# Values and projections of an attention loop as pairs of 64-row half matmuls

## What was changed

Each matmul of the values, of the key, query and value projections and of most output projections, inside the attention loop, is cut along its contraction into two matmuls of 64 rows. Two such halves of different outputs stand next to each other: rows 0-63 for one, rows 64-127 for the other, into two PSUM banks. A second pass does the other halves ("swapped"), once the first pass is complete by a semaphore. For the values the two outputs are the two heads; for the fills they are two neighbouring units, which now take both banks together as a "set". A key or query set has four phases of 8 half matmuls, a set of values or outputs two phases of 16. The swapped half of some batches' values is put behind the next batch's first scores (`owed`), and the second scores of a batch now stand behind it. `MORE` and `LESS` are chosen anew. The fills ahead of the loop, the small norm and bias units and the last quarter of the output projection keep 128 rows.

```diff
-MORE = [3, 5, 11, 20, 22, 30]
-LESS = [0, 7, 13, 17, 25, 29, 31, 33]
+def row_pieces(p, v_units):
+    out = []
+    v_sets = [(("v",) + v_units[0][1:2] + (v_units[i][2],), v_units[i + 1]) for i in range(0, len(v_units), 2)]
+    kq_sets = [(("k", p, g), ("k", p, g + 1)) for g in range(0, 8, 2)] + \
+              [(("q", p, g), ("q", p, g + 1)) for g in range(0, NJ, 2)]
+    for i, s in enumerate(kq_sets):
+        out += [[(s, ph)] for ph in range(4)]
+        if v_sets:
+            v = v_sets.pop(0)
+            out += [[(v, 0)], [(v, 1)]]
+        elif i % 2:
+            out.append([])
+        if i % 2:
+            out[-1].append((("n", p, i // 2), None))
+    rest = [[(v, ph)] for v in v_sets for ph in range(2)] or [[]]
+    rest[min(1, len(rest) - 1)].append((("b", p, 0), None))
+    return out + rest
+MORE = [1, 3, 10, 15, 20, 27]
+LESS = [7, 12, 22, 25, 31, 33]
 FIRST = pair_pieces(0, [("v", 0, c) for c in range(NT)])
 FILL = [[] for _ in range(NBATCH)]
 for _p in range(NP - 1):
     _v = [("v", _p // 2 + 1, c) for c in range(16 * (_p % 2), 16 * (_p % 2) + 16)] if _p < 6 else []
-    _pieces = pair_pieces(_p + 1, _v)
+    _pieces = row_pieces(_p + 1, _v)
     _slots = sorted(list(range(PB)) + MORE) if _v else [b for b in range(PB) if b not in LESS]
     for _b, _piece in zip(_slots, _pieces, strict=True):
         FILL[PB * _p + _b] += _piece
-for _q, _at in ((0, 7), (1, 15), (2, 24)):
-    for _e in range(EC if _q < 2 else EC - 3):
-        FILL[PB * (NP - 1) + _at + _e].append((("o", _q, _e), None))
-LATE = [(("o", 2, _e), None) for _e in range(EC - 3, EC)]
+for _q, _at, _n in ((0, 7, 4), (1, 15, 4), (2, 25, 2)):
+    for _i in range(2 * _n):
+        FILL[PB * (NP - 1) + _at + _i].append(((("o", _q, _i // 2 * 2), ("o", _q, _i // 2 * 2 + 1)), _i % 2))
+LATE = [(("o", 2, _e), None) for _e in range(4, EC)]
 END = [(("o", 3, _e), None) for _e in range(EC)]
-UNIT = {}
+def phases(s):
+    return 4 if s[0][0] in ("k", "q") else 2
+def is_set(unit):
+    return isinstance(unit[0], tuple)
+UNIT, HALF = {}, {}
 for _piece in FIRST + FILL + [LATE, END]:
     for _u, _half in _piece:
-        if _half in (None, 1):
+        if is_set(_u):
+            HALF.setdefault(_u, len(HALF) + 1)
+            if _half == phases(_u) - 1:
+                UNIT[_u[0]] = len(UNIT)
+                UNIT[_u[1]] = len(UNIT)
+        elif _half in (None, 1):
             UNIT[_u] = len(UNIT)
...
+                def fill_set(pair, ph):
+                    ua, ub = pair
+                    n = UNIT[ua]
+                    swapped, part = divmod(ph, phases(pair) // 2)
+                    chunks = range(4 * part, 4 * part + 4) if phases(pair) == 4 else range(EC)
+                    if ph == 0:
+                        tensor.wait_ge(fill_read, n)
+                        if ua[0] in ("k", "q"):
+                            tensor.wait_ge(wqk_landed, 16 * (ua[1] + 1))
+                        elif ua[0] == "v":
+                            tensor.wait_ge(wv_landed[ua[1] % 2], 16 * (ua[1] // 2 + 1))
+                        else:
+                            tensor.wait_ge(wo_landed, 16)
+                            tensor.wait_ge(ao_done, NJ * (NP - 1) + ua[1] + 1)
+                    def half_of(unit, bank, c, rows):
+                        first, last = c == 0 and not swapped, c == EC - 1 and bool(swapped)
+                        if unit[0] in ("k", "q"):
+                            _, _, g = unit
+                            col = (0 if unit[0] == "k" else E) + c * 128
+                            return tensor.matmul(bank[:], wqk[rows, col:col + 128], xn_group(g)[rows, c, :],
+                                                 start=first, stop=last)
+                        if unit[0] == "v":
+                            _, duo, t = unit
+                            return tensor.matmul(bank[:, 0:256], xn_tile(t)[rows, c, :],
+                                                 wv[duo % 2][rows, c * 256:(c + 1) * 256], start=first, stop=last)
+                        _, q, ec = unit
+                        return tensor.matmul(bank[:], wo[rows, c, ec * 128:(ec + 1) * 128],
+                                             ao[rows, c, q * 512:(q + 1) * 512], start=first, stop=last)
+                    if ph == phases(pair) // 2:
+                        tensor.wait_ge(fill_half, HALF[pair])
+                    low, high = slice(0, 64), slice(64, 128)
+                    for c in chunks:
+                        ma = half_of(ua, pf[n % 2], c, high if swapped else low)
+                        mb = half_of(ub, pf[(n + 1) % 2], c, low if swapped else high)
+                    if ph == phases(pair) // 2 - 1:
+                        mb.then_inc(fill_half, 1)
+                    if ph == phases(pair) - 1:
+                        ma.then_inc(fill_full, 1)
+                        mb.then_inc(fill_full, 1)
                 def scores(k):
                     p, j, i, pieces = STEP[k]
                     if i == 0 and j == 0:
@@ -542,45 +619,110 @@
                                                start=True, stop=True)
                     mm.then_inc(sc_done, 1)
-                def values(k):
+                issued = [0, 0]
+                def values(k, swapped):
                     p, j, i, pieces = STEP[k]
-                    if is_first(k):
-                        if j == 0:
-                            tensor.wait_ge(fill_read, v_ready(p))
-                            tensor.wait_ge(ones_set, min(4, 2 * (p // 2) + 2))
-                        if block_of(k) >= 1:
-                            tensor.wait_ge(av_read, 2 * block_of(k))
-                    tensor.wait_ge(exp_done, k + 1)
-                    if masks_of(k):
-                        tensor.wait_ge(masked, MASKED_BY[k])
+                    if not swapped:
+                        if is_first(k):
+                            if j == 0:
+                                tensor.wait_ge(fill_read, v_ready(p))
+                                tensor.wait_ge(ones_set, min(4, 2 * (p // 2) + 2))
+                            if block_of(k) >= 1:
+                                tensor.wait_ge(av_read, 2 * block_of(k))
+                        if issued[1]:
+                            tensor.wait_ge(av_done, issued[1])
+                        tensor.wait_ge(exp_done, k + 1)
+                        if masks_of(k):
+                            tensor.wait_ge(masked, MASKED_BY[k])
+                    else:
+                        tensor.wait_ge(av_half, issued[0])
+                    issued[1 if swapped else 0] += 1
                     for piece in pieces:
                         slot, q0, w, c0, _ = piece
                         for hd in range(2):
+                            low = hd == (1 if swapped else 0)
+                            keys = slice(0, 64) if low else slice(64, 128)
                             mm = tensor.matmul(av[hd][:, q0:q0 + w],
-                                               vv[p % 4][:, slot, hd * 64:hd * 64 + 128],
-                                               ex[k % 4][:, hd * 512 + c0:hd * 512 + c0 + w],
-                                               start=is_first(k), stop=is_last(k) and piece is pieces[-1])
-                    mm.then_inc(av_done, 1)
+                                               vv[p % 4][keys, slot, hd * 64:hd * 64 + 128],
+                                               ex[k % 4][keys, hd * 512 + c0:hd * 512 + c0 + w],
+                                               start=is_first(k) and not swapped,
+                                               stop=swapped and is_last(k) and piece is pieces[-1])
+                    mm.then_inc(av_done if swapped else av_half, 1)
+                def fills(pieces):
+                    for unit, half in pieces:
+                        if is_set(unit):
+                            fill_set(unit, half)
+                        else:
+                            fill(unit, half)
                 for piece in FIRST:
-                    for unit, half in piece:
-                        fill(unit, half)
+                    fills(piece)
+                owed = []
                 for b in range(NBATCH):
+                    sets = [x for x in FILL[b] if is_set(x[0])]
+                    k0, k1 = 2 * b - 2, 2 * b - 1
                     scores(2 * b)
-                    scores(2 * b + 1)
-                    early = b >= 1 and is_last(2 * b - 2)
-                    if early:
-                        values(2 * b - 2)
-                    for unit, half in FILL[b]:
-                        fill(unit, half)
-                    if b >= 1:
-                        if not early:
-                            values(2 * b - 2)
-                        values(2 * b - 1)
-                values(NSTEP - 2)
-                values(NSTEP - 1)
-                for unit, half in LATE + END:
-                    fill(unit, half)
+                    if b == 0:
+                        scores(1)
```

(99 more changed lines are left out.)

## What the kernel has to compute

```python
xn = layernorm(x)                          # x: (4, 4096, 1024)
q = heads(xn @ Wq) + pos                   # 16 heads of 64
k = heads(xn @ Wk) + pos
v = heads(xn @ Wv)
scores = einsum('bhqd,bhkd->bhqk', q, k) / 32, causal
s = concat(softmax(scores) @ v) @ Wo
g = silu(down(silu(xn @ Wg.T) * (xn @ Wu.T)))     # hidden 3072
out = x + s * g
```

## The kernel as it stood

| what | value |
|---|---|
| time, median of 3 runs (lowest) | 1417.81 us (1417.24) |
| span of the profiled execution, slowest core | 1412.8 us |
| spans of the eight cores | 1406.5 to 1412.8 us |
| TensorE matmul busy | 1318.8 us, 93% |
| ScalarE busy | 743.3 us, 53% |
| VectorE busy | 603.5 us, 43% |
| mean granted TensorE clock of the cores | 0.992 to 0.996 |
| chain that ended last | 82% TensorE, 7% ScalarE, 5% issue, 4% VectorE |
| 780 to 870 us: TensorE, ScalarE, VectorE busy | 85.34, 73.81, 39.81 of 90 us |

### One profiled run, no edit

How to read it: one execution, slowest core, us unless ns; L and a number is a source line. 1 busy time by engine, 2 the same in 40 slices (tenths; PEclk the granted TensorE clock), 3 DMA queues, 4 the chain that set the end, 5 groups by cost and what they waited for, 6 DMA issues and landing times.

```text
span 1412.8 us, 22402 instructions; the slowest of 8 cores (1406.5 to 1412.8 us)
## 1 busy us (share of the span) xinstructions
PE 1318.8 (93%) x7272; PEld 597.4 (42%) x7272; DVE 603.5 (43%) x1339; ACT 743.3 (53%) x802; POOL 43.8 (3%) x66
## 2 busy tenths in 40 slices
PE   3899999999999999899999999999999998987997
PEld 1444444444444444544444444444444444332333
DVE  5736455464311112544353443443533534333545
ACT  1322221221111110067888888787888887888772
POOL 1000000010000002000000000000000000000000
PEclk9999999999999999999999999999999999999999
DMA  9433242424334442000000100000000000007885
GB/s 252 109 51 83 53 99 36 99 42 64 49 83 93 80 92 52 16 16 1 16 1 1 31 1 1 16 1 16 1 1 16 1 1 16 1 8 181 228 206 155
DMA packets 31245, 80.22 MB, mean 57 GB/s; under 512 B 3744, under 2 KB 3872, under 8 KB 31008
## 3 DMA queue, kind: packets, MB, share of 16 engines
q1 hardware_dynamic: 23184, 50.37, 12.6%
q0 software_dynamic: 7520, 28.31, 12.4%
q10 hardware_dynamic: 432, 0.10, 0.0%
HBM read 90.31 MB, written 16.78 MB: 76 GB/s over the span
## 4 chain that ended last, share of the span: by engine, by line
PE 82%; ACT 7%; issue 5%; DVE 4%; DMA 2%; DVEq 0%; ACTq 0%; POOL 0%; SPq 0%; POOLq 0%
PE sc L454 16%; PE av L559 14%; PE sc L538 10%; PE pf L496 10%; PE sc L478 8%; PE pf L504 8%; PE av L454 8%; ACT ex L639 5%; PE pf L525 4%; PE av L478 4%; DVE avs L805 1%; DMA wgu<-wgu 1%; ACT rs L626 1%; DMA xo<-x_own 1%; ACT xn L589 1%
## 5 line engine op out<-in xcount | busy, mean ns | idle before, releaser
L639 ACT ACTIVATE ex<-sc,bias 128x1024 bf16<-128x1024 f32 x544 | 578.8, 1113 | 198.7 <-PE sc L538 196.8
L559 PE MATMUL av<-ex,vv 128*128 128x512 bf16 (+3 forms) x1280 | 285.5, 349 | 17.6 <-DVE avs L805 9.8
L454 PE MATMUL sc<-xn,wgu 128*128 128x512 bf16 x1024 | 230.5, 383 | 7.2 <-ACT xn L589 4.0
L538 PE MATMUL sc<-qq,kk 64*128 64x512 bf16 (+3 forms) x1280 | 193.1, 351 | 25.5 <-ACT ex L639 23.6
L496 PE MATMUL pf<-xn,wqk_s 128*128 128x512 bf16 x768 | 195.0, 381 | 7.4 <-DVE vv L752 5.5
L559 PEld LDWEIGHTS av<-ex,vv 128*128 128x128 bf16 x1280 | 117.2, 98 | 139.8 <-issue 43.1
L454 PEld LDWEIGHTS sc<-xn,wgu 128*128 128x128 bf16 x1024 | 100.2, 99 | 127.9 <-issue 12.4
L504 PE MATMUL pf<-wv,xn 128*128 128x256 bf16 x1024 | 131.9, 273 | 3.7 <-DVE vv L752 3.6
L538 PEld LDWEIGHTS sc<-qq,kk 64*128 64x128 bf16 x1280 | 56.2, 93 | 174.1 <-issue 167.6
L606 ACT ACTIVATE tg<-sc 128x512 f32<-128x512 f32 x64 | 38.3, 598 | 164.4 <-PE sc L454 164.4
L454 PE MATMUL av<-xn,wgu 128*128 128x512 bf16 x512 | 117.4, 383 | 1.2 <-ACT xn L589 1.2
(11 more groups left out here) (63 smaller groups left out, 739.2 us busy)
## 6 DMA issues: line engine op xcount, KB each, us to landing
wgu<-wgu POOLq DMA_DIRECT2D x24, 512.0 KB, 6.5
xo<-x_own SPq DMA_DIRECT2D x16, 512.0 KB, 16.1
xr<-x_oth SPq DMA_DIRECT2D x16, 512.0 KB, 6.6
g_spill<-ag SPq DMA_DIRECT2D x32, 256.0 KB, 3.2
gs<-g_spill SPq DMA_DIRECT2D x32, 256.0 KB, 6.9
xs<-x_t SPq DMA_DIRECT2D x32, 256.0 KB, 7.1
out_t<-os SPq DMA_DIRECT2D x32, 256.0 KB, 5.2
wd<-wd POOLq DMA_DIRECT2D x8, 768.0 KB, 9.0
```

The lines of the kernel that those rows point to most:

```text
L454: mm = tensor.matmul(dst, wgu[hc % 4][:, first + ec * 128:first + (ec + 1) * 128], xn_group(q)[:, ec, :], start=(ec == 0), stop=(ec == EC ...
L538: mm = tensor.matmul(sc[k % 2][:, hd * 512 + c0:hd * 512 + c0 + w], kk[p % 2][hd * 64:(hd + 1) * 64, slot * 128:(slot + 1) * 128], qq[p % ...
L559: mm = tensor.matmul(av[hd][:, q0:q0 + w], vv[p % 4][:, slot, hd * 64:hd * 64 + 128], ex[k % 4][:, hd * 512 + c0:hd * 512 + c0 + w], start ...
L639: scalar.activation(ex[k % 4][:], sc[k % 2][:], AF.Exp, scale=SM, bias=bias[:, NJ * p + j:NJ * p + j + 1]).then_inc(exp_done, 1)
```

## On the chip

Slower: a run takes 5.7% more time than it did.

The changed kernel takes 1495.91 us (median of 4 runs, 1494.53 to 1497.88) against 1417.53 us for the kernel before: a ratio of 1.0567, 95% interval 1.0553 to 1.0581. It is slower by 78 us. (One statement ahead of the prediction has to be mended: the four blocks of a pair have 5, 13, 21 and 29 steps, which make the 68, and not 10 to 34.

The account below looks back on a forecast made before the run. The prediction took TensorE to set the pace in the attention loop. Gross gain 49 us from vanished mode steps, less 18 us for fills without double buffering, gave net 31 us, so 1387 us, range 1366 to 1420.

Parts of the forecast that it names:

- gross gain of 49 us: Attention loop: vanishing mode steps save 7.5 us a pair, 45 us for six pairs, plus 4 us for the last two.
- Mode steps of 0.11 us, twice a batch: TensorE in the attention loop: each step between 64-row and 128-row work costs 0.11 us, twice a batch, and would go.
- 2.38 us with the 2.12 us of two exponentials: Clean batch of the attention loop: TensorE sets the pace at 2.38 us; ScalarE's two exponentials take only 2.12.
- Fills that take both banks, 18 us: Fills in the loop lose double buffering: 2.5 us a pair, 15 us for six, plus 3 us in the last pair.
- The wait that the prediction priced, of one set for the sums of another: Next set waits for VectorE's two sums of 0.69 us, about 1.6 us with signals, against some 1.3 us of cover.
- the output sets of the last pair: Output projection in the last pair: sets that take both banks were estimated to cost 3 us.
- The way to the other side: Values waiting behind VectorE bursts, late second scores starving ScalarE: 0.3 us a batch, 82 us, near 1450; slower by over 2%: 0.12.

## Looking back

### Why the prediction was wrong

The prediction was 1387 us, by a gross gain of 49 us from mode steps that vanish and 18 us given back by the fills. The measured time is 1496 us.

**The main cause.** The step that failed is what the sum gives back: 18 us, in which the masks count only as queued behind longer bursts on VectorE, and which has nothing for the values' new place. The change does not only cut matmuls; it puts the first pass of the values in front of the fill, and the prediction never says so. In the kernel before, about 0.9 us of fill stood between the scores and the values of a batch, and the exponential and the masks were finished in its shadow. After it, TensorE, which takes its work in order, stands in front of values whose masks are not done: it waited 58.8 us for masks against 6.3 before. With the first pass put back behind the fill (and the second pass, then the second scores, always behind the next batch's first scores), while all halves stayed, the kernel took 1445.45 us in place of 1495.91 and that wait was 3.8 us. So 50 of the 78 us are the order.

The sets make this wait longer. With the values alone in halves, in the new order but with the old fills, the kernel took 1459.67 us and the wait was 24.7 us. Worked out from the starts and ends of the exponentials and masks in each trace: of the 58.8 us, 24.3 passed while the step's masks were multiplied, and 34.2 before that, with the exponential done and VectorE at other work or waiting for a set to end; of the 24.7 us, 16.0 and 8.6.

**Mode steps of 0.11 us, twice a batch.** Rightly read: they vanish from the timeline. The second step that failed is that their disappearance shortens a batch by 0.22 us, the 49 us of gross gain. The swapped pass must wait for the first, which took 0.12 us of it back with the values behind the fill (2.27 us a clean batch against 2.38), and in the changed kernel the wait for ScalarE's two PSUM buffers took the rest (2.40). The prediction compared 2.38 us with the 2.12 us of two exponentials and took ScalarE to be out of the way; but the second scores wait for an exponential, and what stands behind them waits too. The Trainium skill, page "TensorEngine Tiling (Array Packing)", section "Key Properties", says that a change of the tiling mode drains TensorE. By that rule, this trace agrees: 0.11 us at a change in a clean batch, and at most 0.03 us between runs of one mode that wait for nothing.

The accounts of one pair, the fourth (us; an estimate from the starts in each trace: a matmul of n columns streams for n / 2400 us from its start, which is the pitch of 0.21 us at 512 columns, a 64-row pair for the same time together, and a gap is time in which nothing streams):

| | before | after | values behind the fill |
|---|---|---|---|
| length of the pair | 96.5 | 106.0 | 98.7 |
| streaming if all halves were side by side | 78.3 | 78.3 | 78.3 |
| added where halves do not lie side by side | 0.4 | 2.5 | 2.2 |
| gaps from values to scores | 3.3 | 0.1 | 4.7 |
| gaps from scores to values | 0.7 | 9.3 | 4.1 |
| gaps from scores to a fill | 3.3 | 1.5 | 2.4 |
| gaps from scores to scores | 4.9 | 5.7 | 0.0 |
| all other gaps | 5.6 | 8.6 | 7.0 |

The arithmetic is unchanged; 5.0 us of gaps from values to scores and from scores to a fill were sold for 8.6 us from scores to values and some 6 in the other rows. About 1 of these is the clock, which stood at 0.50 for some 3.5 us of this pair of the changed kernel; the pair before it ran at full clock and took 105.0 us.

**Fills that take both banks, 18 us.** The cause was named, the size was wrong: with the fills alone in sets the kernel took 1458.58 us, 43 more than the kernel before in the same session. The wait that the prediction priced, of one set for the sums of another, was small (3.5 us before value fills). What cost was the norm and bias units, small units of one bank which want it right after a set has filled both: they waited 22.3 us for a bank, and before not at all. Part of this is a wait that moved, since the full units had waited 9.1 us for a bank before and now waited 4.5. Next came the output sets of the last pair (9.1 us, predicted 3). And six batches of a pair take two pieces of fill; the new list moved three of these double pieces from batches which ScalarE limits into batches which TensorE limits. With just these three put back the changed kernel was 14.7 us faster (1481.25 us).

**The way to the other side.** The prediction named it: values that wait for masks or exponentials behind longer bursts on VectorE, 0.3 us in every batch. It gave it 0.12 and 1450 us. The price was too small and its form another: the masks were waited for in 47 of 272 batches, 1.25 us each time, because the fill no longer stood between, and the fills' own loss came on top.

**The clock.** It adds to the loss. In pair 8 the values waited 2.68 us for masks, behind two output units on VectorE, and the 16 half matmuls of the fill that follows took 3.17 us where the next 16 take 1.90 (timeline, then the busy time by stretches, where the number after the engines is the granted clock):

```profile
1374.87 1.04 PE L647 MATMUL av<-ex,vv 64*128 64x384 bf16 x8 [2.68 <-DVE ex L962]
...
1375.68 3.17 PE L592 MATMUL pf<-ao,wo_s 64*128 64x512 bf16 x16
...
1379.54 1.90 PE L592 MATMUL pf<-ao,wo_s 64*128 64x512 bf16 x16
```

```profile
1372.00:1374.80 2.80, 0.19 (x2) 0.00 (x0) 2.59 (x7) 2.12 (x2) 0.00 (x0) 1.00 0.30 111
1375.00:1378.00 3.00, 3.00 (x20) 1.28 (x18) 0.13 (x1) 0.00 (x0) 0.00 (x0) 0.50 0.86 217
```

The clock fell to 0.50, the 1.2 GHz level, after TensorE had been busy for 0.19 of 2.80 us. Each of pairs 1 to 7 also has one wait of 1.96 to 1.98 us for masks. After the one that ended at 937.49 us the clock stood at 0.50 from 938 to 941 us, and so it fell in pairs 1, 5, 6 and 7; in pairs 2 and 3 the same wait left it at 1.00. The mean clock of the slowest core is 0.981, against 0.993 before and 0.991 with the values behind the fill; so the 50 us of the order hold the clock's part too. (1 - 0.981) x 1496 - (1 - 0.993) x 1413 = 18.5 us of full-speed work missing is an upper estimate of its share, since part of it fell into waits. The Trainium skill, page "TensorE: Matmul & The Clock Gate", section "HAM oscillation — how this bites in real kernels", tells of a matmul loop in which waits for DMA between the bursts let the clock fall. This trace agrees, with waits for VectorE in their place.

**What stays open.** With the values behind the fill and the three double pieces put back the kernel still took 1437.4 and 1437.9 us, 22 above the kernel before. In its trace pairs 1 to 6 are 8 us longer than before (norm and bias waits among them), pair 8 is 7.1 us longer (the output sets) and the end 6.5 us; no run took these away one by one. Nor did a run try first pass, second pass and second scores each at its own place.

### What to carry to other kernels

Before a saving per matmul is multiplied by its count, look at what each instruction of an in-order engine hides: fill work between a producer and its consumer is a delay that pays, and moving the consumer in front of it turns another engine's latency into a wait. Here, units that took all buffers at once hit hardest the small units which need one buffer just behind them. A slot list tuned for one unit size is part of the schedule: put double work where the other engine limits.

### What the runs showed of the hardware

Cutting a 128-row matmul into two 64-row halves side by side costs TensorE next to nothing while it streams, even at 256 columns with two weight loads for each 0.11 us: 16 halves took 1.05 us, as 8 whole ones did. What the prediction did not expect is that the dependency between two passes into the same banks (0.12 us behind 0.21 us of other work) costs as much as the change of mode that it was to save (0.11 us), and that a single wait of 2.68 us was followed by 3 us at half the clock; of seven waits of 1.96 to 1.98 us, five were followed by such a stretch.
